# Query products of a gated delta-rule scan: value index moved from innermost to outside the columns

### Which function is being tuned?

```python
def step(S, inp):                                   # S: (B, H, 8, 8)
    qt, kt, vt, at, gft = inp
    bs1 = jnp.einsum('bhk,bhkv->bhv', kt, S)
    S1 = S + at[..., :, None] * bs1[..., None, :]
    S2 = jnp.exp(gft)[..., None] * S1
    bs2 = jnp.einsum('bhk,bhkv->bhv', kt, S2)
    S3 = S2 + at[..., :, None] * bs2[..., None, :] + kt[..., :, None] * vt[..., None, :]
    o = jnp.einsum('bhk,bhkv->bhv', qt, S3)
    return (S3, o)
...
out = out3[:, -N:]          # of (z, z, o) per token: every third row is an o, of the last third of the tokens
gate = jax.nn.sigmoid(x @ Wo1 @ Wo2)
out = out * gate
out = (out - mu) * jax.lax.rsqrt(var + LN_EPS) * ln_w
return out @ Wout
...
x = x + attention(layernorm(x))
x = x + moe(layernorm(x))   # shared FFN plus the expert chosen by the router
```

### Which lines change?

The products of a step and half were stored as 128 columns x of four value indices v each, v innermost. Now they are stored as four runs of 128 columns, one for each v. GpSimd goes through its operands in the same order as before and writes with a step of 128 numbers between successive v; the moving operand of the sums' matmuls reads 128 consecutive numbers of each step where it read every fourth of 512.

```diff
-        qs = early[:, :].rearrange("p (s h x v) -> p s h x v", s=L2, h=2, v=4)
+        qs = early[:, :].rearrange("p (s h v x) -> p s h v x", s=L2, h=2, v=4)
...
-                    G.tensor_tensor(qs[:, i, h],
+                    G.tensor_tensor(qs[:, i, h].rearrange("p v x -> p x v"),
                                     state[:, h].rearrange("p (x v) -> p x v", v=4),
                                     qT[:, i * P:(i + 1) * P].unsqueeze(2).to_broadcast([P, P, 4]),
                                     ALU.mult).then_inc(s_q[h], 1)
...
                         ins = T.matmul(bank[4 + g][m * 2 * H:(m + 1) * 2 * H, 0:(hi - lo) * P], heads,
-                                       qs[:, lo:hi, v // 4, :, v % 4], start=not odd, stop=bool(odd),
+                                       qs[:, lo:hi, v // 4, v % 4, :], start=not odd, stop=bool(odd),
                                        tile_position=(0, m * 2 * H))
```

### What does the profiler show before the change?

One profiled execution on the slowest core, in us unless ns is written; L12 is line 12 of the kernel. 1 busy time (PEld: TensorE's weight loads), 2 busy tenths in 40 slices (PEclk: granted clock), 3 DMA queues, 4 the chain that ended last, 5 costly groups with the idle time before them and its releaser, 6 DMA issues.

```text
span 570.7 us, 7245 instructions
## 1 busy us (share of the span) xinstructions
PE 507.8 (89%) x1949; PEld 262.5 (46%) x1949; DVE 473.2 (83%) x813; ACT 271.2 (48%) x567; POOL 386.3 (68%) x392
## 2 busy tenths in 40 slices
PE   3799989999999999898778888989999999788992
PEld 1544434455545434344345545544545337453441
DVE  4889999999989999999978898759999997743651
ACT  3567654454555544522264356554445433722431
POOL 3188797978787888874877633437777776566654
PEclk9999999999999999999999999999999999898997
DMA  6920115930000169100061112420010001123450
GB/s 170 205 65 18 37 46 133 298 83 0 1 1 1 52 188 350 37 1 1 34 188 38 47 46 79 108 64 20 28 38 18 10 0 28 38 92 122 122 134 6
DMA packets 40635, 42.06 MB, mean 74 GB/s; under 512 B 4537, under 2 KB 33847, under 8 KB 40217
## 3 DMA queue, kind: packets, MB, share of 16 engines
q1 hardware_dynamic: 36628, 35.08, 22.8%
q0 software_dynamic: 2928, 6.09, 3.6%
q10 hardware_dynamic: 1040, 0.43, 0.3%
HBM read 24.00 MB, written 18.19 MB: 74 GB/s over the span
## 4 chain that ended last, share of the span: by engine, by line
PE 59%; DVE 19%; issue 7%; POOL 6%; ACT 5%; DMA 2%; SPq 0%; POOLq 0%; DVEq 0%; ACTq 0%
DVE grown L1721 6%; PE ps L2299 5%; PE ps L2247 5%; PE ps L2257 5%; PE ps L2248 5%; POOL grown L1318 4%; PE ps L2302 4%; DVE ps L1755 3%; PE ps L2375 3%; PE ps L2003 3%; PE ps L2324 3%; PE ps L2378 3%; PE ps L2376 3%; PE ps L2229 3%; PE ps L2313 2%
## 5 line engine op out<-in xcount | busy, mean ns | idle before, releaser
L1721 DVE TENSOR_TENSOR grown<-ps,steps 128x1536 f32<-128x1536 f32 x64 | 112.1, 1752 | 1.7 <-ACT ps L884 0.2
L1318 POOL TENSOR_TENSOR grown<-grown 128x512 f32<-128x512 f32 x64 | 80.6, 1268 | 41.0 <-DVE grown L1743 40.4
L2247 PE MATMUL ps<-grown,cst 128*128 128x512 f32 x128 | 68.5, 616 | 12.3 <-DVE grown L1721 11.9
L1063 ACT ACTIVATE uv<-ps 128x512 f32<-128x512 f32 x64 | 38.1, 597 | 64.7 <-DVE grown L1743 63.3
L1197 POOL TENSOR_TENSOR uv<-uv,steps 128x512 f32<-128x512 f32 x64 | 67.5, 1076 | 0.0
L2248 PE MATMUL ps<-grown,cst 128*128 128x512 f32 x128 | 65.4, 592 | 0.0
L2257 PE MATMUL ps<-uv,cst 128*128 128x512 f32 x128 | 60.4, 594 | 0.5 <-POOL uv L1197 0.5
L1406 POOL TENSOR_TENSOR early<-state,qT 128x512 f32<-128x512 f32 x22 | 37.7, 1712 | 32.2 <-DVE state L1735 32.2
L1743 DVE TENSOR_TENSOR grown<-ps,steps 128x512 f32<-128x512 f32 x64 | 43.5, 680 | 5.0 <-PE ps L2247 4.4
L1749 DVE TENSOR_TENSOR ps<-ps,steps 128x512 f32<-128x512 f32 x64 | 44.2, 691 | 1.8 <-PE ps L2248 1.7
L1755 DVE TENSOR_TENSOR ps<-ps,grown 128x512 f32<-128x512 f32 x60 | 41.6, 693 | 4.2 <-POOL grown L1318 3.1
(11 more groups left out here) (268 smaller groups left out, 1117.2 us busy)
## 6 DMA issues: line engine op xcount, KB each, us to landing
steps<-gate_up_proj SPq DMA_DIRECT2D x1, 4096.0 KB, 16.5
slot_rows<-no_row SPq DMA_DIRECT2D x1, 2698.5 KB, 13.9
steps<-slot_rows SPq DMA_DIRECT2D x10, 257.0 KB
xs_others<-zeros SPq DMA_DIRECT2D x1, 2496.0 KB, 10.9
steps<-xs_others SPq DMA_DIRECT2D x19, 128.0 KB, 2.2
ys_others<-e_y SPq DMA_DIRECT2D x19, 128.0 KB, 1.8
early<-chain_m SPq DMA_DIRECT2D x4, 512.0 KB, 5.8
xf<-x SPq DMA_DIRECT2D x4, 495.0 KB
```

What stands on the lines that cost most here:

```text
L1063: S.activation(ucopy[:, h], bank[2 * h + 1], ACT.Copy).then_inc(s_uc[h], 1)
L1318: G.tensor_tensor(decayed[:, h], decayed[:, h], work[:, h, 1], ALU.add).then_inc(s_add[h], 1)
L1721: V.tensor_tensor(grown[:, :, h].rearrange("p e (x w) -> p e x w", w=HD), st, per_col(tile, FF, 3, h, HD), ALU.mult).then_inc(s_prod[h], 1)
L2247: T.matmul(bank[2 * h + 1], c["block"], work[:, h, 1], start=True, stop=True).then_inc(s_usum[h], 1)
```

### What were the times without the change?

| | |
|---|---|
| time, median of 3 runs | 571.85 us (571.33 to 572.81) |
| the profiled execution's own time | 572.5 us |
| its span in the trace | 570.7 us |
| busy share: TensorE, VectorE, GpSimd, ScalarE | 89%, 83%, 68%, 48% |
| 440 to 453 us: TensorE, VectorE, GpSimd busy of 13.00 us | 11.87, 11.62, 9.91 us |
| 453 to 460 us, with the sums of the first group: of 7.00 us | 7.00, 6.67, 4.75 us |
| 460 to 469 us, with the sums of the second group: of 9.00 us | 9.00, 8.19, 6.75 us |
| 473 to 480 us, with the sums of the last two groups: of 7.00 us | 7.00, 5.25, 3.96 us |

### What was expected?

TensorE and VectorE were taken as nearly full, with VectorE's recurrence becoming the limit between the groups. Savings of 1.4 + 1.0 = 2.4 us took 571.85 to 569.4 us; predicted 569.5 us, 8 times in 10 within 567.9 to 573.6 us.

### Did it help?

Run time stayed within half a per cent, down by 0.49%.

The changed kernel takes 569.09 us, the median of 11 runs (566.47 to 570.58); the kernel before takes 571.7 us beside it (11 runs, 569.80 to 573.05). The ratio is 0.9951 with a 95% interval of 0.9937 to 0.9965: half a per cent faster.

What follows compares the result with a forecast made beforehand.

Steps and rivals of the forecast that it cites:

- the step of four and not the column tiling: Output sums' matmuls: reading every fourth number makes them slow, so consecutive reads should take half the time.
- The 0.93 us put down for a pass of the slow sums: Output sums: a group of four steps takes 3.79 us, read as four side-by-side passes of 0.93 us over 512 columns.
- the sums would give back 1.9, 1.9 and 1.4 us of TensorE: Output sums: 1.9 us saved in each of the first two groups, 1.4 us in the last two, 5.2 us of TensorE.
- only VectorE's waits for TensorE, 0.61 and 0.75 us, could go: Between the groups: VectorE's recurrence becomes the limit, so only these waits can go, about 1.4 us.
- TensorE's queue behind the last state would bring another 1.0 us: Behind the last state: TensorE's backlog of variances, sums and centring shrinks, giving 1.0 us of the last 1.4.
- the scattered store of GpSimd would be free: GpSimd's product: writing each number 512 bytes from the one before, 22 times, costs nothing in the likeliest case.
- The way to a slower kernel, 0.5 us on each product: GpSimd's scattered write delays its decay over eleven steps, ending about 575 us; slower by over 0.3% had chance 0.20.
- The sum of 2.4 us: Whole kernel: 1.4 us between the groups plus 1.0 us behind the last state, from 571.85 to 569.4 us.
- its two terms: The 1.4 us of VectorE's waits between the groups and the 1.0 us of TensorE's backlog behind the last state.

### Why was the prediction right, and where its terms were off?

The kernel went from 571.7 to 569.09 us, and the main cause is settled: TensorE passes over a float32 operand half as fast when it reads every fourth number as when it reads consecutive ones. A pass over 512 columns took 0.90 us with a step of four, 0.45 us with a step of two and 0.43 us without a step, on the whole array and at a granted clock of 1.00 (7.89 us for 18 passes without a step). With four column tiles side by side, each reading its own stream, a group of sums of four sets of such passes fell from 3.79 to 1.92 us, also at a granted clock of 1.00. The stage from the first step of the second sweep to the end of the last centring took 101.01 us before and 98.71 us after. With the old store and only the read made consecutive it lost 2.39 us; with the new store and the old read it lost nothing (101.01 us both times).

The Trainium skill, "Advanced Engine Details and Errata", section "SBUF Cachelines", has a rule for it: the memory is read in lines of 16 bytes, and full speed wants at least two hits in a line. These runs agree: by that rule a step of two float32 numbers makes two hits, and it measured 0.45 us; a step of four makes one, and it measured 0.90 us. They show the cost, not the lines themselves.

Point by point:

- That the step of four and not the column tiling was slow, read from two column tiles elsewhere that pass over 512 consecutive numbers in 0.48 us: right. The whole array, without column tiles, took the same doubling (0.90 against 0.43 us a pass). The 0.93 us put down for a pass of the slow sums lies between two readings: 3.79 us over four is 0.95 us, and the weight loads in that group start 0.90 us apart.
- That the sums would give back 1.9, 1.9 and 1.4 us of TensorE: measured 1.87, 1.86 and 1.20 us, 4.9 us where 5.2 were forecast. The last two groups fell from 2.91 to 1.07 + 0.64 = 1.71 us.
- That only VectorE's waits for TensorE, 0.61 and 0.75 us, could go between the groups: both went, and so did a third wait, of 0.19 us, but the last state came 1.13 us earlier instead of 1.4 (from 95.50 to 94.37 us behind the start of the stage). The step that was left out is GpSimd: VectorE now waits 0.38 and 0.37 us for GpSimd's decay, which was hidden behind the waits for TensorE before. Read by starts, VectorE's three instructions that had waited for TensorE came 0.27, 0.69 and 0.83 us sooner behind the one ahead of them, 1.79 us together, and the two that now wait for the decay came 0.29 and 0.34 us later behind theirs, 0.63 us together. When one wait goes, the next engine's comes up behind it.
- That TensorE's queue behind the last state would bring another 1.0 us: 2.30 - 1.13 = 1.17 us, but not all from the 1.4 us of the last two groups, as forecast. With the new layout for the last two groups alone, the last state stayed where it was and the stage was 0.66 us shorter, held by VectorE's gating, for which the centring waited 0.47 us. With it for the first two groups alone, the stage was 1.71 us shorter: 1.21 us ahead of the last state, and 0.50 us behind it, as the queue ahead of the last sums was shorter. So of the 1.17 us about 0.66 come from the last two groups and 0.50 from the first two.
- That the scattered store of GpSimd would be free: right, 1,106 ns for the shortest product against 1,091 ns, and 2,144 against 2,134 ns in the median. The way to a slower kernel, 0.5 us on each product, didn't come about.
- The sum of 2.4 us: 2.30 us in the trace of the stage, 2.6 us in the medians (571.7 to 569.09 us), with an interval from 2.0 to 3.6 us. That the sum came so close is in part luck: its two terms were off by 0.27 us one way and 0.17 us the other. Of the 4.9 us that TensorE no longer spends on the sums, less than half shortens the stage. Another 1.7 us shows as TensorE's idle time in the stage, which grew from 2.45 to 4.13 us: it waits for VectorE's products and 0.31 us for GpSimd's last one. The other 0.9 us isn't resolved, as records of TensorE overlap.

### What carries over to other kernels?

Look at the step of a matmul's moving operand: for float32 a step of four numbers doubled each pass (0.90 against 0.43 us), and a step of two was almost free (0.45 us), so it can be enough to interleave less rather than not at all. Put the scatter on the engine that writes the operand if its price is small there; here GpSimd wrote with steps of 512 bytes for 10 to 15 ns a product. Where engines hand work to each other in every step, count a saving on one of them only up to the next engine's wait, and look up which engine that will be.

### What did the runs show of the hardware that was not expected?

The two profiled executions differ by 5.0 us of span, the stage by 2.30 us. The rest, 2.7 us, comes with TensorE's granted clock in two stretches behind it, whose instructions the change doesn't touch. In the shared network the engine had waited for VectorE, 2.82 us in the execution before and 2.69 us in the one after, and then ran the same 16 records at a granted clock of 0.58 before and at 1.00 after. The second stretch stands at the start of the last experts, behind a wait for their rows. Both stretches (columns: stretch, its length, busy time of TensorE, its weight loads, VectorE, ScalarE and GpSimd with the records that reach into it, granted clock, DMA share, GB/s), first before and then after:

```profile
493.26:496.68 3.42, 3.42 (x17) 3.42 (x18) 1.16 (x4) 3.04 (x8) 0.84 (x1) 0.58 0.14 38
...
519.09:523.93 4.84, 4.84 (x15) 1.33 (x16) 1.07 (x3) 1.15 (x3) 3.92 (x5) 0.65 0.39 122
```

```profile
490.90:492.95 2.05, 2.05 (x17) 2.05 (x18) 1.16 (x4) 2.02 (x8) 1.75 (x2) 1.00 0.23 64
...
515.27:518.41 3.14, 3.14 (x15) 1.02 (x16) 0.82 (x2) 1.16 (x3) 2.53 (x3) 1.00 0.54 175
```

That is 3.42 against 2.05 us and 4.84 against 3.14 us, 3.1 us together and so a little over the rest. Before, TensorE ran them for the most part at the lower level of 1.2 GHz, after at 2.4 GHz. The first stretch doesn't simply go with the layout: with the read alone changed the 16 records took 3.51 us, although the stage is as short as the changed kernel's and the wait ahead of them was 2.69 us, as in the changed kernel's trace; with the last two groups alone changed they took 2.05 us. But whether the change makes the lower clock rarer is open. The wait for VectorE ahead of these records was longest, 2.82 and 2.83 us, in the two traces with the old read everywhere (the kernel before, and the one with the store alone changed), and both ran these records for the most part at the lower clock; in the six others it was 2.62 to 2.69 us, and three of them stayed at 1.00. Over the whole run the changed kernel had a mean granted clock of 0.993 or more in 4 of 11 runs, which took 566.5 to 568.0 us, and the kernel before in 3 of the 58 runs beside the experiments; the changed kernel's other 7 runs took 568.6 to 570.6 us. So the medians hold some of the clock too. One pair of traces would have told of 5 us; the stage between two fixed instructions, 2.30 us at a granted clock of 1.00 in both, tells the size of the change itself, and the medians agree with it within their interval.
